# GIN layers on Trainium2: raw rows stored by the middle phase, the batch norm applied per partition in the next edge and input phases

**Profile.** One profiled execution on the slowest core, in us unless ns is written; L12 is line 12 of the kernel. 1 busy time (PEld: TensorE's weight loads), 2 busy tenths in 40 slices (PEclk: granted clock), 3 DMA queues, 4 the chain that ended last, 5 costly groups with the idle time before them and its releaser, 6 DMA issues. The chain is left out here.

```text
span 11620.0 us, 220996 instructions
## 1 busy us (share of the span) xinstructions
PE 8646.9 (74%) x45810; PEld 6105.7 (53%) x45810; DVE 7282.7 (63%) x23151; ACT 4940.1 (43%) x13139; POOL 4749.1 (41%) x4733
## 2 busy tenths in 40 slices
PE   6999959977657767766787777369944798448986
PEld 1354437756556656555566765356433554335544
DVE  7999864445675565565687777566345663457545
ACT  0366605531374464543463355135421454214446
POOL 0377705547547437245426624730037200471002
PEclk9999959988889999988898888579955798558985
DMA  0000002226666676776663356555465655656556
GB/s 6 2 3 3 3 16 67 66 79 205 208 207 192 203 261 191 240 243 186 192 236 123 96 197 222 154 184 191 160 211 156 194 182 174 198 153 203 175 169 197
DMA packets 994205, 1786.43 MB, mean 154 GB/s; under 512 B 181326, under 2 KB 184468, under 8 KB 993596
## 3 DMA queue, kind: packets, MB, share of 16 engines
q1 hardware_dynamic: 855868, 1548.00, 40.6%
q0 software_dynamic: 137984, 234.70, 8.3%
HBM read 1033.88 MB, written 748.13 MB: 153 GB/s over the span
## 5 line engine op out<-in xcount | busy, mean ns | idle before, releaser
L746 POOL DMA_INDIRECT rows<-h,idx x1568 | 1529.2, 975 | 918.4 <-issue 459.7
L831 DVE TENSOR_TENSOR acc<-acc,part 128x128 f32 (+1 forms) x3136 | 942.0, 300 | 1118.6 <-issue 434.9
L872 PE MATMUL part<-equal,relu 128*128 128x128 f32 x2352 | 607.0, 440 | 941.1 <-DVE acc L831 484.9
L1555 PE MATMUL spread<-z,select 128*128 128x128 f32 x6272 | 905.4, 290 | 306.5 <-issue 166.2
L872 PEld LDWEIGHTS part<-equal,relu 128*128 128x128 f32 x2352 | 523.8, 328 | 1024.4 <-DVE acc L831 619.9
L1555 PEld LDWEIGHTS spread<-z,select 128*128 128x128 f32 x6272 | 799.5, 200 | 392.4 <-issue 221.0
L1580 POOL TENSOR_TENSOR inverse<-spread,minus_half 128x4 f32<-128x4 f32 x392 | 489.2, 1248 | 1042.2 <-DVE spread L1593 1042.2
L1780 POOL MEMSET power<- 128x2 f32 (+1 forms) x6 | 0.6, 100 | 2129.0 <-POOLq L1816 1108.1
L763 ACT ACTIVATE relu<-plus 128x512 f32<-128x512 f32 x294 | 185.0, 629 | 1318.3 <-DVE plus L808 1318.3
L485 PE MATMUL look<-table,lo_t 128*128 128x392 f32 x1568 | 698.5, 527 | 6.8
L1929 ACT ACTIVATE wide_sb<-wide,affine 128x512 f32<-128x512 f32 x588 | 456.6, 778 | 574.4 <-PE wide L1952 518.6
(11 more groups left out here) (341 smaller groups left out, 22988.8 us busy)
## 6 DMA issues: line engine op xcount, KB each, us to landing
near<-sum_r SPq DMA_DIRECT2D x686, 256.0 KB, 4.1
sum_r<-acc SPq DMA_DIRECT2D x392, 256.0 KB
own<-self_q SPq DMA_DIRECT2D x294, 256.0 KB
sum_r<-sum_sb SPq DMA_DIRECT2D x294, 256.0 KB
plus<-groups SPq DMA_DIRECT2D x294, 256.0 KB, 2.8
h_in<-h SPq DMA_DIRECT2D x294, 256.0 KB
groups<-u_t SPq DMA_DIRECT2D x294, 256.0 KB
z_t<-groups SPq DMA_DIRECT2D x294, 256.0 KB
```

The lines of the kernel that those rows point to most:

```text
L746: nc.gpsimd.indirect_dma_start(rows[:, ring, j, :], None, table, bass.IndirectOffsetOnAxis(ap=idx[:, ring, j:j + 1], axis=0)).then_inc(cam ...
L831: nc.vector.tensor_tensor(to, to, of, ALU.add).then_inc(gathered, 1)
L872: last = nc.tensor.matmul(part_ps[par][0][:, j * P:(j + 1) * P], source_rows[:, held, j, :], equal[:, par, j, :], start=True, stop=True)
L1555: t = nc.tensor.matmul(spread_ps[par][:, j * P:(j + 1) * P], select[:, par, j, :], z[:, par, j, :], start=True, stop=True)
```

**Timings so far.**

| what | value |
|---|---|
| device time, median of 3 runs | 11580.71 us (11576.01 to 11606.83) |
| profiled execution | 11621.84 us, span 11620.0 us |
| TensorE matmul busy | 8646.9 us (74%) |
| VectorE busy | 7282.7 us (63%) |
| ScalarE busy | 4940.1 us (43%) |
| GpSimd busy | 4749.1 us (41%) |
| DMA | 1786.43 MB, mean 154 GB/s |

**Task.**

```python
h = x @ W_atom + b_atom
ea = edge_attr @ W_bond + b_bond
for i in range(L):
    msg = jax.nn.relu(h[src] + ea)
    agg = jax.ops.segment_sum(msg, dst, num_segments=N)
    z = (1.0 + eps[i]) * h + agg
    z = z @ W1[i] + b1[i]
    z = jax.nn.relu(_bn(z, g1[i], be1[i]))     # 256 wide
    z = z @ W2[i] + b2[i]
    h = jax.nn.relu(_bn(z, gn[i], bet[i]))     # 128 wide
return h @ W_out + b_out
```

**Change tried.**

`gin_middle` of layers 0 and 1 now also turns its raw result (before the second batch norm) and stores it as rows; `gin_out` is gone. The scale and shift of the second batch norm are computed at the start of the next `segment_sum`. There, the gathered raw rows of each group are turned on TensorE, ScalarE applies scale, shift and relu per partition out of PSUM (a plain copy in layer 0), VectorE adds the bonds, which are now stored turned, TensorE turns the sum back, and ScalarE's relu reads it from PSUM. The new `gin_next` takes the place of `gin_in` in layers 1 and 2: it reads the turned raw blocks, applies the batch norm on ScalarE, and forms `(1 + eps) h + agg` with features on partitions; the sums are spread with the operands of the product exchanged, so that they come out turned. The bond table is made turned by one product of 512 columns instead of four of 128 and a bias product. Rings in `gin_middle` grow from two to four.

```diff
-                    wait(sp, ready, g - SPAN + 1, passed_sp)
+                    wait(sp, backed, g - SPAN + 1, passed_sp)
...
-            stages = [(front, 5)] if added is not None or messages is not None else []
+            stages = [(front, 8 if added is not None else 5)] if added is not None or messages is not None else []
...
-                wait(pool, both if added is not None else summed, g - SPAN + 1, passed)
+                wait(pool, in_turned if added is not None else summed, g - SPAN + 1, passed)
...
+            if norm is not None:
+                pool_norm(pool)
...
+            def mid_part(i, g, slot):
+                par = slot % 2
+                wait(act, in_turned, g + 1)
+                wait(act, both, g - 1)
+                if norm is None:
+                    nc.scalar.copy(mid[:, par, :], in_ps[par][:, :]).then_inc(mid_made, 1)
+                else:
+                    nc.scalar.activation(mid[:, par, :], in_ps[par][:, :], ACT.Relu, bias=affine[:, 0, 1:2],
+                                         scale=affine[:, 0, 0:1]).then_inc(mid_made, 1)
+
             def relu_part(i, g, slot):
-                wait(act, both, g + 1)
+                wait(act, backed, g + 1)
                 wait(act, summed, g - 1)
-                nc.scalar.activation(relu[:, slot % 2, :, :].rearrange("p j d -> p (j d)"), plus[:, slot % SPAN, :], ACT.Relu).then_inc(ready, 1)
+                nc.scalar.activation(relu[:, slot % 2, :, :].rearrange("p j d -> p (j d)"), back_ps[slot % 2][:, :], ACT.Relu).then_inc(ready, 1)
...
-            stages = [(relu_part, 2)] if added is not None else []
+            if norm is not None:
+                act.wait_ge(affine_in, 1)
+            stages = [(relu_part, 1), (mid_part, 4)] if added is not None else []
             stages += [(scale, late)] if weight is not None else []
             stages += [(take, late if weight is None else late - 1)] if not plain else []
             if table is not None:
-                stages += [(stage, 5)]
+                stages += [(stage, 5 if added is None else 11)]
...
             def add(i, g, slot):
                 ring = slot % SPAN
-                wait(v, came[ring], 16 * J * (2 * i + slot // SPAN + 1))
+                wait(v, mid_made, g + 1)
                 wait(v, plussed[ring], 16 * (2 * i + slot // SPAN + 1))
-                nc.vector.tensor_tensor(plus[:, ring, :], plus[:, ring, :], rows[:, ring, :, :].rearrange("p j d -> p (j d)"),
-                                        ALU.add).then_inc(both, 1)
+                nc.vector.tensor_tensor(plus[:, ring, :], plus[:, ring, :], mid[:, slot % 2, :], ALU.add).then_inc(both, 1)
...
+            if norm is not None:
+                v_norm(v)
             nc.vector.memset(acc[:, :, :, :], 0.0).then_inc(carried, 1)
             v.wait_ge(carried, 1)
             stages = [(collect, 0), (build, 2)]
-            stages += [(add, 2)] if added is not None else []
+            stages += [(add, 3)] if added is not None else []
...
+            def turn_in(i, g, slot):
+                par, ring = slot % 2, slot % SPAN
+                wait(pe, came[ring], 16 * J * (2 * i + slot // SPAN + 1))
+                wait(pe, mid_made, g - 1)
+                for j in range(J):
+                    last = nc.tensor.transpose(in_ps[par][:, j * P:(j + 1) * P], rows[:, ring, j, :], k["ident"][:, :])
+                last.then_inc(in_turned, 1)
+
+            def turn_out(i, g, slot):
+                par, ring = slot % 2, slot % SPAN
+                wait(pe, both, g + 1)
+                wait(pe, ready, g - 1)
+                for j in range(J):
+                    last = nc.tensor.transpose(back_ps[par][:, j * P:(j + 1) * P], plus[:, ring, j * P:(j + 1) * P], k["ident"][:, :])
+                last.then_inc(backed, 1)
...
-            stages = [(sum_part, 0)]
+            stages = [(turn_out, 2)] if added is not None else []
+            stages += [(sum_part, 0)]
+            stages += [(turn_in, 5)] if added is not None else []
...
-                nc.vector.tensor_copy(out[:, par, :], out_ps[par][:, :]).then_inc(out_down, 1)
+                nc.vector.tensor_scalar(out[:, par, :], out_ps[par][:, :], m["bond_col"][:, :], None, ALU.add).then_inc(out_down, 1)
...
-                nc.tensor.matmul(out_ps[par][:, :], k["one_rows"][:, :], m["bond_b"][:, :], start=True, stop=False)
-                for j in range(J):
-                    t = nc.tensor.matmul(out_ps[par][:, j * P:(j + 1) * P], rows_t[:, par, j * P:(j + 1) * P], m["bond"][:, :],
-                                         start=False, stop=j == J - 1)
-                t.then_inc(made, 1)
+                nc.tensor.matmul(out_ps[par][:, :], m["bond"][:, :], rows_t[:, par, :], start=True, stop=True).then_inc(made, 1)
...
             for j in range(J):
-                t = nc.tensor.matmul(spread_ps[par][:, j * P:(j + 1) * P], select[:, par, j, :], z[:, par, j, :], start=True, stop=True)
+                of, by = (z, select) if turned_out else (select, z)
+                t = nc.tensor.matmul(spread_ps[par][:, j * P:(j + 1) * P], of[:, par, j, :], by[:, par, j, :], start=True, stop=True)
...
+def gin_next(nc, k, m, layer, affine, y_cols, sums, z_cols, stats):
...
+        y_in, u_t = (sb(n, [P, RING, W]) for n in ("y_in", "u_t"))
+        h_t = sb("h_t", [P, 2, W])
...
+        spread_ps, spreads, window_in, level_in, choose_in, turn_in, down_in, spread_in = spread_sums(
+            nc, k, ph, "r", sums, u_made, 1, turned_out=True)
...
+            def front(i, g, slot):
+                wait(sp, h_made, g - RING + 1, passed_sp)
+                sp.dma_start(y_in[:, slot, :], block_of(y_cols, g)).then_inc(came[slot], 16)
+
+            def back(i, g, slot):
+                wait(sp, u_made, g + 1, passed_sp)
+                sp.dma_start(block_of(z_cols, g), u_t[:, slot, :]).then_inc(stored[slot], 16)
+            paced(sp, (back, 0), window_in(sp), (front, 5), ring=RING)
+            for slot in range(RING):
+                sp.wait_ge(stored[slot], 16 * ((G + RING - 1 - slot) // RING))
+
+        @block.scalar
+        def _(act):
+            def hidden(i, g, slot):
+                wait(act, came[slot], 16 * (i + 1))
+                wait(act, u_made, g - 1)
+                nc.scalar.activation(h_t[:, slot % 2, :], y_in[:, slot, :], ACT.Relu, bias=affine[:, 0, 1:2],
+                                     scale=affine[:, 0, 0:1]).then_inc(h_made, 1)
+            paced(act, level_in(act, mybir.EngineType.Activation, nc.scalar.copy), (hidden, 2), down_in(act), ring=RING)
+
+        @block.vector
+        def _(v):
+            def front(i, g, slot):
+                par = slot % 2
+                wait(v, h_made, g + 1)
+                wait(v, spreads, g + 1)
+                wait(v, wide, 2 * (g - RING + 1))
+                wait(v, stored[slot], 16 * i)
+                nc.vector.scalar_tensor_tensor(u_t[:, slot, :], h_t[:, par, :], m["eps_row"][:, layer:layer + 1], spread_ps[par][:, :],
+                                               ALU.mult, ALU.add).then_inc(u_made, 1)
+
+            def back(i, g, slot):
+                last = isinstance(g, int) and g == G - 1
+                for h in range(2):
+                    wait(v, wide, 2 * g + h + 1)
+                    group_stats(nc, stats, h, g, wide_ps[slot % 2][h][:, :], last).then_inc(counted, 1)
+            paced(v, (front, 1), choose_in(v), (back, 0), ring=RING)
+
+        @block.tensor
+        def _(pe):
+            def back(i, g, slot):
+                wait(pe, u_made, g + 1)
+                wait(pe, counted, 2 * (g - 1))
+                for h in range(2):
+                    nc.tensor.matmul(wide_ps[slot % 2][h][:, :], m["gin1"][:, layer, h * P:(h + 1) * P], u_t[:, slot, :],
+                                     start=True, stop=True).then_inc(wide, 1)
+            paced(pe, (back, 0), spread_in(pe), turn_in(pe), ring=RING)
...
+def gin_middle(nc, k, m, layer, z_cols, stats, y_cols, stats2, y_rows=None):
...
+            def rows_out(i, g, slot):
+                wait(sp, rows_down, g + 1, passed_sp)
+                sp.dma_start(rows_of(y_rows, g), y_sb[:, slot, :]).then_inc(rows_stored[slot], 16)
+            paced(sp, *([(rows_out, -3)] if y_rows is not None else []), (back, -1), (front, 3), ring=RING)
...
+            def rows_part(i, g, slot):
+                wait(act, backed, g + 1)
+                wait(act, rows_stored[slot], 16 * i)
+                nc.scalar.copy(y_sb[:, slot, :], back_ps[slot % 2][:, :]).then_inc(rows_down, 1)
+            paced(act, *([(rows_part, -2)] if y_rows is not None else []), (hidden, 0), ring=RING)
...
+            def part(i, g, slot):
+                par = slot % 2
+                wait(v, product, g + 1)
+                group_stats(nc, stats2, 0, g, y_ps[par][:, :], isinstance(g, int) and g == G - 1).then_inc(counted, 1)
+                wait(v, stored[slot], 16 * i)
+                if y_rows is not None:
```

(144 more changed lines are left out.)

**Estimate beforehand.** It took transfers to bound `gin_out`, TensorE `gin_middle` and `gin_in`, and GpSimd's gathers `segment_sum`. Terms -400 - 90 + 556 + 90 = +156 us gave 11740 us, range 11600 to 12000.

**Effect.** The edit cost 2.7% of the run time.

| | before | after |
|---|---|---|
| device time, median | 11586.75 us (11576.01 to 11606.83, 4 runs) | 11903.37 us (11874.8 to 11916.36, 4 runs) |
| ratio | 1 | 1.0268 (95% interval 1.0244 to 1.0292) |
| profiled span | 11620.0 us | 11897.3 us |

The kernel became 317 us slower. First the phases of the kernel after as windows of its trace, in order: `segment_sum` of layer 0, `gin_middle` of layer 0, `segment_sum`, `gin_next` and `gin_middle` of layer 1, `segment_sum` and `gin_next` of layer 2. The columns are those of the earlier trace rows.

A forecast was written before the change was run, and what follows sets the result against it.

The forecast's parts named there:

- `gin_middle`, predicted +556 us: `gin_middle`, layers 0 and 1: lost overlap makes each phase 622 us instead of 344, +278 a layer.
- The step that failed in size: `gin_middle`, layers 0 and 1: 6.35 us a group, from products priced at 3.45 us and a turn at 0.55.
- the serial round: `gin_middle`, per group in series: both products 3.45, turn 0.55, copy at most 0.78, relu pair 1.57; 6.35 us.
- `segment_sum`, predicted +90 us: `segment_sum`, three layers: denser work raises the clock part of the time, +30 us a layer.
- a ring through two engines: `segment_sum`, per group: product 2.07, collect to add 2.69, turn 1.09; 5.85 us at half clock, 4.3 at full.
- the fill: `segment_sum`, time to a phase's first sum: the prediction has no term for it.
- half clock throughout in these phases: Edge phases (`segment_sum`): if the clock stays at half throughout, the kernel takes near 11850 us.
- `gin_out`, predicted -400 us: `gin_out`, layers 0 and 1: two transfer-limited phases of 200 us each are removed.
- `gin_in` to `gin_next`, -90: Layers 1 and 2: four turns a group go, at most 54 us a layer, counted as -90 us for two.
- The prediction's way to be faster: `gin_middle`: relu pair stays hidden behind the products, costing only turns, +108 us; kernel about 11200 us; faster given 0.09.

**Why the prediction was right in direction and half the size.**

The forecast was 11740 us, 160 us more than before; measured were 11903 us, 317 more. It was added up from four phases, and the two that were to grow grew by more than said.

**`gin_middle`, predicted +556 us, measured +650: the main cause.** The prediction said that ScalarE's copy of the turned rows, listed ahead of its relu pair, would wait for a turn that TensorE issues behind the next product, and that products, turn, copy and pair would so run in series. That is what happened: TensorE waited 397 us for the relu, and the two phases grew from 347 to 671 and 674 us. With nothing moved but the pair ahead of the copy they took 390 us each and the whole kernel 11356 us in place of 11903. Of the loss of 325 us a phase, 282 is this order; the rest, 43 us, is the turns' own time on TensorE (with the order mended a group takes 3.85 us, before the change 3.42).

**The step that failed in size: the clock in that phase.** The prediction priced the serial round (both products, turn, copy, relu pair) at 6.35 us with the clock at full speed throughout. At full speed the round took 6.13 us, less than said. But while it waits TensorE idles 2.1 us in every round, and in 34 of 97 rounds part of the work ran at the granted clock of 0.50 (1.2 GHz): those took 7.89 us. The mean clock of the phase fell from 1.00 to 0.91, and back to 0.99 with the wait taken out. 34 rounds times 1.76 us are 60 us a phase, 120 us for two. The cheaper rounds at full speed give back about 43 us, and the start and end of the phases, which 98 rounds do not hold, account for the rest of the 94 us.

**`segment_sum`, predicted +90 us, measured +148.** The prediction saw a ring through two engines: TensorE's product, VectorE's collect of the parts, its build of the next 0/1 columns and its add of the bonds, TensorE's turn back, and the next product. It put it at 5.85 us a group at half clock, slower than the gathers, and 4.3 at full clock, faster than they are. One group at half clock took 5.82 us. The clock was granted at 0.63 to 0.66 (0.50 before), and the pace came out at 5.41 to 5.48 us a group, against 5.11 to 5.17 before: 84 us over three layers, near the 90. With the add moved ahead of the build in this phase (and the pair ahead of the copy in `gin_middle`) the pace went back to 5.15 to 5.17 us and the phases from 571-580 to 548-550 us. The second step that failed is one that the prediction put at nothing, the fill, which is the time to a phase's first sum: TensorE turns the gathered rows of five groups ahead of the first sum, so that sum waits for five groups of gathers. It starts 29 us into layer 0 instead of 10, and about 34 instead of 11 in the later layers, where the batch norm stands ahead; together 65 us. With fewer groups ahead the first sum came at 15 us in layer 0 and 21 in the others; two of the three phases fell by 13 and 14 us, the third by 3, where traces of unchanged code differ by up to 10. The prediction's time for half clock throughout in these phases, near 11850 us, does not follow from its own terms: 98 groups of 5.85 us are 573 us, 50 more than the 523 it started from, and three times 50 in place of 90 give about 11800.

**`gin_out`, predicted -400 us, measured -395; `gin_in` to `gin_next`, -90 and -81.** Both terms held. The new input phase takes 0.4 us less a group, without its turns, and is still limited by TensorE, busy 303 of 308 us.

**The other side.** The prediction's way to be faster, the relu pair hidden behind the products, would have given about 11200 us. With the pair moved ahead of the copy it was 11356 us, with the add moved ahead of the build as well 11265 us, so with two stages listed otherwise the change gains 2.8% (ratio 0.9721 to the kernel before), where as it was ordered it cost 2.7%.

**What to carry to other kernels.**

An engine runs its stages in the order they are listed, so a new stage that waits for another engine delays every stage behind it. For each stage added, follow the waits once around: if they close a ring through several engines that is longer than a group takes without it, the ring's sum is the pace. Moving one stage in the list can be worth more than the phase that the change removes: here 564 us over two phases, against 395 for `gin_out`. Stages that run several groups ahead also have a price at the start of a phase, about the lead times the pace of whatever feeds them: five groups at 5.2 us, with the first sum at 29 us.

**What the runs showed of the hardware.**

- TensorE's clock fell again and again in a phase that kept the engine busy 465 of 671 us (69%) and, in its rounds, idle for no more than 2.1 us at a time; its mean was 0.91. Before, the engine was busy 338 of 344 us and the clock stayed at 1.00, and with the wait taken out, 382 of 390 us busy, it was 0.99. The Trainium skill, "TensorE: Matmul & The Clock Gate", section "HAM oscillation — how this bites in real kernels", tells of a kernel whose waits for DMAs, of about 3 to 5 us between bursts of matmuls, bring the half clock back before every burst. The trace agrees that waits between bursts bring it back, and shows it with shorter ones: with 2.1 us in every round, 34 of 97 rounds ran partly at 0.50.
- The time of the instruction that issues a gather on GpSimd depends on what VectorE does beside it: in the edge phases 0.95 us with VectorE idle, 1.15 us where it overlaps the add of the bonds and then the clearing of `acc`, 1.70 us where it overlaps the clearing and then the add. In the traces of all seven kernels 1438 of some 8200 gathers took over 1.05 us, and every one of them overlaps the add or the build of the 0/1 columns, the two VectorE instructions there with both inputs in SBUF. Beside the clearing alone (112 gathers) or the collect alone (1990), which reads its parts from PSUM, none took more than 1.01 us. The Trainium skill, "SBUF — State Buffer", section "Who interferes with whom", says that a VectorE instruction with two inputs in SBUF contends with a GpSimd instruction that reads SBUF. The traces agree as to which instructions slow a gather; why the clearing just ahead of the add makes it 1.70 us stays open.
